# A decoder kernel: the stage of projections and convolution before a selective scan, rebuilt

### What does this kernel compute?

```python
xh, z = split(x @ in_proj.T)                       # 256 channels each, in two chunks of 128
xc = silu(conv_b + sum(xp[:, k:k + L] * conv_w[:, k] for k in range(4)))
dt, Bm, Cm = split(xc @ x_proj.T, [64, 80])        # 64 + 16 + 16 columns
delta = softplus(dt @ dt_w.T + dt_b)
def step(h, inp):                                  # a scan over time, 16 states per channel
    u_t, d_t, B_t, C_t = inp
    h = h * exp(d_t[:, :, None] * A) + (d_t * u_t)[:, :, None] * B_t[:, None, :]
    return h, einsum('bds,bs->bd', h, C_t)
y = (y + xc * D) * silu(z)
return y @ out_proj.T
```

### What was edited?

- Softplus is one ScalarE activation from the accumulator, with the bias. Relu, Abs, Exp, Ln, the polynomial, the comparison, the predicated copy and the sum are gone.
- The projection to dt and the one to B and C are one float32 matmul with 96 output rows; the three bfloat16 parts and their selector are gone. A row of B is broadcast by a float32 matmul with a column of the identity; B and C rows are stored to memory straight from the copy that also feeds the delta projection.
- The steps go by chunk of 128 channels and by half of the batch, in a new order on every engine, with other banks of the accumulator. The large load of bias rows is issued after the loads of the context and of its weights.
- The gain and bias of the context's norm are applied in the copy out of the accumulator; the value bias of cross-attention is folded into its output bias by one small matmul.
- Top-two routing: the position search is replaced by comparisons and minima, nine small VectorE operations. The tables of times of cross-attention are other ones.

```diff
@@ loads
-            sp.dma_start(ROW[:, :], rows.to_broadcast([128, rows.shape[1]])).then_inc(ld_c, 16)
+            sp.dma_start(CTX[:, :, :], ctx.rearrange("b t c -> t b c")).then_inc(ld_k, 16)
             sp.dma_start(CTXT[:, :, :], ctx_t).then_inc(ld_ctx, 16)
-            sp.dma_start(CTX[:, :, :], ctx.rearrange("b t c -> t b c")).then_inc(ld_ctx, 16)
             sp.dma_start(WX0[:, :], w_x0).then_inc(ld_ctx, 16)
+            sp.dma_start(ROW[:, :], rows.to_broadcast([128, rows.shape[1]])).then_inc(ld_r, 16)
...
-            sp.wait_ge(*mact.at("bc_rows"))
-            sp.dma_start(BC, BCROWS).then_inc(bc_stored, 16)
-            sp.wait_ge(bc_stored, 16)
-            sp.wait_ge(*mdve.at("delta", 1))
+            for d in range(2):
+                sp.wait_ge(*mact.at("dts", d))
+                sp.dma_start(BC[2 * DS * d:2 * DS * (d + 1), :], DTS[d][DR:DR + 2 * DS, :]).then_inc(bc_stored[d], 16)
+            for d in range(2):
+                sp.wait_ge(bc_stored[d], 16)
@@ VectorE
+            def conv(d):
+                taps = ("tap0", "tap1", "tap2", "conv")
+                for c in range(NC):
+                    dst = U[d][:, c, :].rearrange("p (b t) -> p b t", b=B)
+                    dve.wait_ge(*mact.at(f"xp{c}", d))
...
+            def delta_u(d):
+                for c in range(NC):
+                    dve.wait_ge(*mact.at(f"delta{c}", d))
+                    i = dve.tensor_tensor(DU[d][:, c, :], DELTA[d][:, c, :], U[d][:, c, :], ALU.mult)
+                i.then_inc(*mdve.did("du", d))
...
-                dve.copy_predicated(SPL[d].rearrange("p c n -> p (c n)"), SMALLE[d], SPT[d])\
-                   .then_inc(*mdve.did("pick", d))
...
-                        i = dve.max_index(TOPI[:, b, :], top[:, b, :], lg[:, b, :])
...
+                dve.scalar_tensor_tensor(other[j], other[j], float(2 * E0), iota, ALU.mult, ALU.add).then_inc(*route.did(f"at{j}"))
+                dve.wait_ge(*route.at(f"at{j}"))
+                dve.tensor_reduce(first[:, :, j], other[j], AX, ALU.min).then_inc(*route.did(f"first{j}"))
@@ ScalarE
-            act.wait_ge(ld_c, 48)
+            act.wait_ge(ld_c, 32)
...
-                    act.activation(SPR[d][:, c, :], bank(4 + 2 * c, 2), ACT.Relu, bias=DTB[d][:, c:c + 1])\
-                       .then_inc(*mact.did(f"relu{c}", d))
-                    act.activation(SPE[d][:, c, :], bank(4 + 2 * c, 2), ACT.Abs, bias=DTB[d][:, c:c + 1])\
-                       .then_inc(*mact.did(f"abs{c}", d))
...
-                    i = act.activation(SPL[d][:, c, :], SPE[d][:, c, :], ACT.Ln, bias=ONES[:, 0:1])
+                    act.activation(DELTA[d][:, c, :], bank(6 * c, 2), ACT.Softplus, bias=DTB[d][:, c:c + 1])\
+                       .then_inc(*mact.did(f"delta{c}", d))
...
+            x_part(0, 0)
+            x_part(0, 1)
             act.wait_ge(*mdve.at("rope7"))
             act.activation(SMALL[:, 3, :, 0:4], SMALL[:, 1, :, 0:4], ACT.Abs).then_inc(*mact.did("sin_abs"))
             act.activation(SMALL[:, 6, :, 0:4], SMALL[:, 1, :, 0:4], ACT.Sin)
+            x_part(1, 0)
+            x_part(1, 1)
+            z_part(0, 0)
+            z_part(0, 1)
+            u_part(0, 0)
+            z_part(1, 0)
+            z_part(1, 1)
...
+            u_part(0, 1)
             act.wait_ge(*mdve.at("rope8"))
             act.activation(SMALL[:, 5, :, 0:4], SMALL[:, 3, :, 0:4], ACT.Sin).then_inc(*mact.did("sin"))
...
+            u_part(1, 0)
+            low_and_bc(0)
...
+            u_part(1, 1)
+            delta(0)
+            low_and_bc(1)
+            c_by_token(0)
+            delta(1)
@@ TensorE
+            for d in range(2):
+                for c in range(NC):
+                    in_project(d, c)
+            for d in range(2):
+                for c in range(NC):
+                    pe.wait_ge(*mact.at(f"xp{c}", d))
+                    in_project(d, NC + c)
...
-                mm(bank(0), SEL[:, s:s + 1].to_broadcast([128, 128]), S3[d][:, h * HALF:(h + 1) * HALF]).then_inc(b_row, 1)
+                rows_ = slice(DR, DR + 2 * DS)
+                mm(bank(0), IDN[rows_, DR + s:DR + s + 1].to_broadcast([2 * DS, 128]), DTS[d][rows_, h * HALF:(h + 1) * HALF])\
+                    .then_inc(b_row, 1)
```

More of the change, by code:

```diff
@@ L442, in decoder_kernel @@
         XP.append(f.take(NC, B, T + DC - 1))
-        SMALLE.append(f.take(NC * N).bitcast(I32))
-        second_u = f.o
-        f = Region(second_u, WF1)
+        DTS.append(f.take(N))
         U.append(f.take(NC, N))
         DELTA.append(f.take(NC, N))
[L448 to L453, removed]
         def slots(n, **sizes):
@@ L566, in decoder_kernel @@
         both = range(2)
[L567 to L581, removed]
@@ L582, in decoder_kernel @@
-        mpool = Steps(sem("pool_mamba"), [("rstd",), ("crstd",), ("poly1", 1), ("delta", 0), ("du", 1)])
+        mpe = Steps(sem("pe_mamba"), [("xnt", 0), ("xnt", 1)] + [(k, d) for d in both for k in ("xz0", "xz1")]
+                    + [(k, d) for d in both for k in ("xz2", "xz3")]
+                    + [("kt0",), ("xp", 0), ("v0",), ("dt0", 0), ("dt1", 0), ("xp", 1), ("c_tok", 0), ("dt0", 1), ("dt1", 1),
+                       ("c_tok", 1), ("ct",), ("x0_bo",)]
+                    + [("y0", h, d) for h in both for d in both] + [("out", 0)])
@@ new lines, in decoder_kernel @@
+        mact = Steps(sem("act_mamba"), [("nega",), ("xnt", 0), ("xnt", 1), ("xp0", 0), ("xp1", 0), ("sin_abs",), ("xp0", 1), ("xp1", 1),
[3 rows of a table added]
+        mdve = Steps(sem("dve_mamba"), [("const",), ("stats",), ("mv",), ("var",), ("xn", 0), ("xn", 1)] + [(f"rope{i}",) for i in range(8)]
+                     + [("nega",), ("diag",), ("pad", 0), ("pad", 1), ("cstats",), ("cmv",), ("cvar",)]
+                     + [(k, 0, c) for c in range(NC) for k in ("tap0", "tap1", "tap2", "conv")] + [("rope8",)]
+                     + [(k, 1, c) for c in range(NC) for k in ("tap0", "tap1", "tap2", "conv")]
+                     + [("rope",), ("cn",), ("du", 0), ("du", 1), ("edge",), ("x0_bo",),
+                        ("y", 0, 0), ("y", 0, 1), ("y", 1, 0), ("xb",), ("y", 1, 1)])
@@ L588, in decoder_kernel @@
             sem("state_" + k) for k in ("b_row", "da", "bu", "bu_pool", "h", "hc", "ht", "ht_scaled", "y_sum"))
-        bc_stored = sem("bc_stored")
+        bc_stored = [sem(f"bc_stored{d}") for d in both]
         b_loaded = [sem(f"b_loaded{i}") for i in range(ROWS_AHEAD)]
@@ L761, in _ @@
             dve.wait_ge(*mpool.at("rstd"))
-            norm_all(mdve, XN, X, 128, "xn")
-            dve.wait_ge(ld_c, 48)
+            for h in range(2):
+                norm_all(mdve, XN, X, 128, "xn", h)
+            dve.wait_ge(ld_c, 32)
             posf, ang, k, rr = (SMALL[:, i, :, 0:4] for i in range(4))
@@ L833, in _ @@
-            parts(0)
+                        i.then_inc(*mdve.did(taps[kk], d, c))
+            def delta_u(d):
[3 more added lines that the diff above has]
+                i.then_inc(*mdve.did("du", d))
+            conv(0)
+            dve.wait_ge(*mact.at("sin_abs"))
+            dve.tensor_scalar(rr, rr, -1.0, float(np.pi / 2), ALU.mult, ALU.add).then_inc(*mdve.did("rope8"))
@@ L834, in _ @@
+            conv(1)
+            dve.wait_ge(*mact.at("sin"))
+            for g in range(2):
+                dve.tensor_copy(ROPE[:, 0, :, g, :], SMALL[:, 5, :, 0:4])
+            dve.tensor_scalar(ROPE[:, 1, :, 0, :], SMALL[:, 6, :, 0:4], -1.0, None, ALU.mult)
+            dve.tensor_copy(ROPE[:, 1, :, 1, :], SMALL[:, 6, :, 0:4]).then_inc(*mdve.did("rope"))
             dve.wait_ge(*mpool.at("crstd"))
             norm_all(mdve, CTX, CTX, M, "cn")
-            dve.wait_ge(*mdve.at("cn"))
-            dve.tensor_tensor(CTX[:, :, :], CTX[:, :, :], row_b("gm", M), ALU.mult).then_inc(*mdve.did("cg"))
@@ L865, in _ @@
-            poly(1)
-            pick(1)
-            dve.wait_ge(*mdve.at("pick", 1))
-            for c in range(NC):
-                i = dve.tensor_tensor(DELTA[1][:, c, :], SPR[1][:, c, :], SPL[1][:, c, :], ALU.add)
-            i.then_inc(*mdve.did("delta", 1))
-            dve.wait_ge(*mdve.at("delta", 1))
-            dve.tensor_tensor(DU[1][:, 0, :], DELTA[1][:, 0, :], U[1][:, 0, :], ALU.mult).then_inc(*mdve.did("du", 1))
-            dve.wait_ge(*mpool.at("delta", 0))
-            for c in range(NC):
-                i = dve.tensor_tensor(DU[0][:, c, :], DELTA[0][:, c, :], U[0][:, c, :], ALU.mult)
@@ L878, in _ @@
-            i.then_inc(*mdve.did("du", 0))
+            delta_u(0)
+            delta_u(1)
             for d in range(2):
@@ L883, in _ @@
             i.then_inc(*mdve.did("edge"))
-            dve.wait_ge(*mdve.at("edge"))
-            dve.wait_ge(*mpool.at("du", 1))
+            dve.wait_ge(ld_r, 16)
+            dve.wait_ge(*mpe.at("x0_bo"))
+            dve.tensor_tensor(row("x0_bo"), row("x0_bo"), PS[:, 7, 0:D], ALU.add).then_inc(*mdve.did("x0_bo"))
+            dve.wait_ge(*mdve.at("x0_bo"))
             def gate(h, d):
@@ L1098, in _ @@
```

(175 more changed lines are left out.)

261 lines of the change are left out of this document (83 added, 178 removed), and 39 rows, old and new, of tables (X0_TIMES, mact).

### What does the profiler show before the change?

How to read it: one execution, slowest core, us unless ns; L and a number is a source line. 1 busy time by engine, 2 the same in 40 slices (tenths; PEclk the granted TensorE clock), 3 DMA queues, 4 the chain that set the end, 5 groups by cost and what they waited for, 6 DMA issues and landing times.

```text
span 770.8 us, 12680 instructions
## 1 busy us (share of the span) xinstructions
PE 644.2 (84%) x4604; PEld 440.7 (57%) x4616; DVE 515.3 (67%) x1046; ACT 433.1 (56%) x977; POOL 257.7 (33%) x204
## 2 busy tenths in 40 slices
PE   2885567777777778896999999999988887999995
PEld 1322245454554566673566678777755574777774
DVE  4998999999999968884446776763457663212213
ACT  2557278787888816761222667766658662333331
POOL 0104688788888664320001122220042522000000
PEclk9997589999999997997999999999999998999998
DMA  7000243333433137000000000000000000000000
GB/s 226 0 0 14 65 113 99 79 108 84 109 97 82 42 121 340 2 3 0 1 1 1 1 2 2 2 1 2 2 1 2 2 3 0 1 1 1 14 1 14
DMA packets 14192, 31.57 MB, mean 41 GB/s; under 512 B 1859, under 2 KB 4787, under 8 KB 13491
## 3 DMA queue, kind: packets, MB, share of 16 engines
q1 hardware_dynamic: 14131, 30.77, 13.3%
HBM read 29.97 MB, written 0.79 MB: 40 GB/s over the span
## 4 chain that ended last, share of the span: by engine, by line
PE 51%; DVE 26%; issue 11%; ACT 7%; POOL 2%; DMA 1%; SPq 0%; DVEq 0%; POOLq 0%; ACTq 0%
PE ps L1741 44%; DVE arena L913 13%; DVE ps L906 3%; ACT ps L1567 2%; DMA rows<-in_rows 1%; PE ps L2235 1%; PE ps L1962 1%; PE ps L2115 1%; ACT arena L1604 1%; PE ps L2116 1%; DVE arena L856 1%; ACT w_f L1581 1%; DVE w_f L856 1%; PE ps L1842 1%; ACT w_f L1707 1%
## 5 line engine op out<-in xcount | busy, mean ns | idle before, releaser
L1741 PEld LDWEIGHTS ps<-w_f,arena 128*128 128x128 f32 (+1 forms) x1056 | 108.4, 172 | 41.1 <-issue 34.8
L1741 PE MATMUL ps<-w_f,arena 128*128 128x128 f32 (+1 forms) x1056 | 113.4, 276 | 2.8 <-DVE arena L1300 1.5
L1604 ACT ACTIVATE arena<-ps 128x512 f32<-128x512 f32 (+4 forms) x140 | 65.9, 502 | 57.5 <-PE ps L1741 18.9
L913 DVE TENSOR_TENSOR_SCAN arena<-ps,w_f 128x1024 f32<-128x1024 f32 x40 | 89.3, 2266 | 0.8 <-PE ps L1741 0.5
L1842 PE MATMUL ps<-consts,arena 128*128 128x128 f32 x320 | 50.6, 282 | 41.6 <-DVE arena L913 26.5
L1734 ACT ACTIVATE arena<-ps,cols 128x512 f32<-128x512 f32 x64 | 43.6, 686 | 64.3 <-PE ps L1741 64.3
L1842 PEld LDWEIGHTS ps<-consts,arena 128*128 128x128 f32 x320 | 36.0, 142 | 67.8 <-DVE arena L913 40.5
L1127 DVE SCALAR_TENSOR_TENSOR arena<-ps,arena 128x128 f32<-128x128 f32 x64 | 18.0, 344 | 81.1 <-PE ps L1741 81.1
L1741 PE MATMUL ps<-arena 77*32 77x128 f32 (+6 forms) x800 | 68.8, 344 | 2.5 <-POOL arena L1404 0.7
L1741 PE MATMUL ps<-x_kv_input_t,w_f 128*128 128x512 f32 x128 | 67.0, 609 | 0.3 <-DVE small L1312 0.3
L1389 POOL TENSOR_TENSOR arena<-arena 128x1024 f32<-128x1024 f32 x24 | 57.4, 2391 | 29.2 <-DVE arena L913 29.2
(11 more groups left out here) (319 smaller groups left out, 1321.9 us busy)
## 6 DMA issues: line engine op xcount, KB each, us to landing
w_f<-b_c_rows SPq DMA_DIRECT2D x40, 256.0 KB, 3.6
arena<-b_c_rows SPq DMA_DIRECT2D x24, 256.0 KB, 4.3
w_f<-in_w_f SPq DMA_DIRECT2D x1, 4548.0 KB
w_f<-in_w_f SPq DMA_DIRECT2D x1, 3072.0 KB, 10.6
rows<-in_rows SPq DMA_DIRECT2D x1, 1216.0 KB, 10.5
w_m<-in_w_m SPq DMA_DIRECT2D x1, 1088.0 KB, 7.3
w_m<-in_w_x SPq DMA_DIRECT2D x1, 1024.0 KB, 12.7
residual<-in_x SPq DMA_DIRECT2D x1, 512.0 KB, 3.8
```

The source lines that it names most:

```text
L913: dve.tensor_tensor_scan(HB[n % RING].rearrange("p c n -> p (c n)")[:, way], decay[:, way], added[:, way], 0.0, ALU.mult, ALU.add).then_in ...
L1604: act.activation(dst, src, func, **k).then_inc(*L_["act"].did(step, n))
L1741: return pe.matmul(out_, lhs, rhs, start=start, stop=stop, **k)
```

### How long did it take before?

| what | value |
|---|---|
| time, median of 3 runs (lowest, highest) | 776.65 us (771.02, 778.6) |
| time of the profiled execution | 772.59 us |
| span of the profiled execution | 770.8 us |
| TensorE, VectorE, ScalarE, GpSimd busy | 84%, 67%, 56%, 33% of the span |
| 66.0 to 93.3 us: VectorE, GpSimd, ScalarE busy | 24.65, 16.88, 11.73 us |
| 93.3 to 271.0 us (the scans): VectorE, TensorE busy | 173.69, 130.84 us |
| 271.0 to 365.0 us (cross-attention, routing): TensorE, VectorE busy | 76.21, 68.56 us |

### Faster or slower?

New time over old: 0.9564, so faster.

| what | before | after |
|---|---|---|
| time, median of 4 runs each (lowest, highest) | 774.08 us (771.02, 778.6) | 740.77 us (740.29, 743.24) |
| ratio of the times, 95% interval | | 0.9564 (0.951 to 0.9617) |
| time of the profiled execution, its span | 772.59, 770.8 us | 743.24, 741.5 us |

The account below looks back on a forecast made before the run. VectorE was taken to bound the stage ahead of the first scan, from the convolution on, and the scans. 776.65 - 38 (earlier first scan) + 2 (B rows) - 1 (routing, cross-attention) gave about 739.5 us; predicted 739, range 730 to 750.

Parts of the forecast that it names:

- VectorE bounds the old stage from the convolution on: Stage ahead of the scans: VectorE sets its length through conversions, polynomials and predicated copies of 4.40 us each.
- No scan can start before delta and B exist, and the stage adds its length in full: Stage ahead of the 64 scans: its whole length counts in the time, with the first scan at 93.33 us before.
- The projections start near 12.5 us, the first tap near 17.5, both directions end near 36: Input projections and convolution: start near 12.5 us instead of 16.04, taps at 9.1 us a direction, both done near 36.
- Last Silu near 39, x projection near 44.5, last Softplus near 50, at 1.1 us each like Relu: Between convolution and scans: Silu ends near 39 us, x projection near 44.5, delta projection and Softplus near 50.
- First scan near 55, behind ScalarE's table load and two decays: End of the stage ahead of the scans: c_by_token, context copy, Exp's table load, two decays; near 55 us, 38 earlier.
- Float32 B rows: 2 us: Scans: each of 24 B rows costs TensorE 0.86 instead of 0.38 us, mostly in idle time; 2 us charged.
- Routing and the new order of cross-attention give back 1 us: Cross-attention and routing, behind the scans: the changes there were to save about 1 us.
- The rival, 780 us, by float32 rows that delay ScalarE's decays in all 24 rounds: Scans: transposes and decays 1.7 us later per round, table switches taking the first stage's gain; about 780 us, slower 0.02.

### Why was the prediction right, and which terms were mis-sized?

The prediction was 739 us, 730 to 750, with 0.96 for faster; the time was 740.77, a ratio of 0.9564. **The cause of the measured outcome is that the first of the 64 scans starts at 56.76 us in place of 93.33, 36.57 us sooner; two later stages give 3.35 and 2.91 back.** It takes two parts of the change together. VectorE had 25.3 us of softplus work in the old stage (polynomials, comparisons, two predicated copies of 4.60 and 4.40 us, two sums, between 57.9 and 86.1 us), and one activation of 1.11 us in each of four places replaces it. But in the old order, the new softplus alone brought 10.7 us of first scan and a time of 763.29 us, a ratio of 0.9861, since a chain of ScalarE and TensorE ran hidden beside VectorE's work and took its place: ScalarE's copies, eight value matmuls of cross-attention and eight for their bias, together 10.13 us at a granted clock of 0.54, then the skip terms and the first B row. And the new order with the old softplus put back brought 4.2 us, and a time of 773.67, a ratio of 0.9987, whose interval of 0.9947 to 1.0026 shows no gain. The steps between, added one after the other to the kernel with softplus alone, took the first scan from 82.64 to 73.66 (value matmuls moved ahead and their bias left out), 70.83 (merged float32 projection), 64.46 (one copy moved ahead of a Silu that waited), and the whole change stands at 56.76; how the last 7.7 us divide was not separated.

Step by step:

- *VectorE bounds the old stage from the convolution on.* Too simple. In the kernel before the chain of waits is mostly TensorE's from 35.7 to 52.8 us (8.66 and 7.32 us of projections) and passes to VectorE only behind that, and the removal of VectorE's softplus work alone brought 10.7 us. The forecast of the new stage did not rest on that: it went through the new order step by step, TensorE's steps too.
- *No scan can start before delta and B exist, and the stage adds its length in full.* Right: the 36.57 us gained there arrive at the end, less the 6.3 us that two later stages give back and 1.0 in the rest.
- *The projections start near 12.5 us, the first tap near 17.5, both directions end near 36.* Right: 12.48, 17.33 and 36.2. The projections' start is less sure than it looks, as it hangs on when a small load lands: 8.97 us in this profile, 12.82 in that of the kernel with the old softplus put back.
- *Last Silu near 39, x projection near 44.5, last Softplus near 50, at 1.1 us each like Relu.* Right within 1.5 us: 37.9, 43.1, 49.9, and 1.11 us. By the Trainium skill, page "ScalarE: Activation LUTs", section "Step-by-step: what each stage is for", ScalarE's throughput is the same for every function. By that rule, the trace agrees: 1.11 us for Softplus and for Relu on 128 x 1024.
- *First scan near 55, behind ScalarE's table load and two decays.* 1.8 us too early, and by the wrong engine: the decays into the first scan's buffer were done at 55.57, while TensorE's fold of the value bias, skip terms and B row ended at 55.41 and VectorE's product with that row, 55.50 to 56.74, released the scan. These eight instructions of TensorE took 4.47 us; the mean granted clock of the 16.5 us up to the scan was 0.79.
- *Float32 B rows: 2 us.* Mis-sized: 3.35 us more in the scans, and 3.1 went when the rows were made in bfloat16 again. A row was priced at 0.86 us of TensorE; its two instructions took 1.12 in the trace at full clock, beside 0.38 for a bfloat16 row. The cost isn't spread over the 24 rows as I had it. A steady round takes 8.01 or 8.02 us with either form; the 3.1 lie at the three turns, where the scans change direction or half of the batch: 0.46, 0.48 and 2.16 us, the last where the granted clock fell to 0.66 over 5 us. The rows' own price is thus 1.4 us; the other 1.7 need the fall of the clock as well, which also came in the kernel with bfloat16 rows, there in two steady rounds at 0.25 us each. Of the twelve turns in four profiles with float32 rows four show the fall, and the scans took 180.1 to 183.5 us by their number.
- *Routing and the new order of cross-attention give back 1 us.* The step that failed, with the wrong sign: this stretch is 2.91 us longer in the profile, 93.69 in place of 90.78. With the new routing but the old order of cross-attention it took 91.21, 91.42, 90.45 and 90.32 us in four kernels; with the new order it took 93.69, 93.72 and 92.44 in three, at a mean granted clock of 0.85 to 0.87 in place of 0.89 to 0.91. So the new routing alone is no gain of note, and the rest of the change there, the new tables of times and the folded bias, goes with some 2.4 us more. What in it costs them, and whether the lower clock is cause or effect, was not tried.
- *The rival, 780 us, by float32 rows that delay ScalarE's decays in all 24 rounds.* It didn't come: the steady rounds kept their length, and ScalarE's table loads ahead of the first scan were four in place of six.

That the sum came within 1.3 us of the time is luck in part. The first stage gained 1.4 us less than its 38, the rows cost 1.4 more than their 2, cross-attention and routing took 2.9 more where 1 less was forecast, which is 3.9, and the rest took 1.0 more: 7.7 us on the wrong side. Against that the median of before stood at 774.08 in place of 776.65, and the medians differ by 4.0 us more than the two profiled spans do.

### What carries over to other kernels?

When a costly piece of work is to leave the path that sets a stage's end, walk the other engines' chains through the same stretch first: what the removal alone is worth ends where the next of them ends (here at 10.7 of 32 us), and the order of the others has to be rebuilt with it. Put the expected time on each step of the new order, not on the stage; that is what held here. And in an in-order queue, a short copy that feeds another engine belongs ahead of work that waits for a third one: moving one of 1.0 us brought the first scan 6.4 us forward.

### What did the runs show of the hardware that I had not expected?

- A gap in TensorE's work was followed by a longer stretch at the lower clock. After 5.62 idle us the granted clock was 0.59 over 13.3 us; with the gap cut to 1.16 us it was 0.84 over the same stretch, and the same eight matmuls took 5.50 in place of 7.16 us. The fall itself came in both, at about 42 us; the clock was back at 1.00 by 49 us with the short gap, and not before 55 with the long one.
- The clock also fell with no long gap: at the third turn of the scans TensorE was busy for 5.00 of 5.00 us at a granted clock of 0.66, where the lighter bfloat16 row left it 4.36 busy at 1.00. In the two other turns of the same kernel the price of the float32 row was 0.46 and 0.48 us; with the clock's fall it was 2.16. The same fall came at four of twelve such turns in four kernels with float32 rows, and at none of twelve in four with bfloat16 rows; but one of these had it twice in a steady round, where it cost 0.25 us. What a fall costs depends on where it comes.
- ScalarE's table load took 1.28 us and no further gap was seen: 37.90 begins right behind an activation that ends at 37.88, and the next starts at 39.19.
- The same small load, issued at 3.5 us in both, landed by 8.97 us in one profile and at 12.82 in another, where the projections began 2.75 us later.
